# Scores of the first cross attention split into reduced-precision parts, and the delta rule's chunk matrices in quarters

### Which function is being tuned?

```python
# first cross attention: 16 heads of 64; keys and values from the 512 tokens and the 77 context rows
q = heads(ln(ln(x)) @ Wq);  k, v = heads(concat(ln_g(ln(x)), ln_g(ctx)) @ Wkv)   # kept in short
x = x + merge(softmax(q @ k.T * 64 ** -0.5) @ v) @ Wo

# delta rule: 16 heads of 8, for each token t
v_new = (v_t - einsum('bhd,bhdm->bhm', k_t, S)) * b_t
S = S + einsum('bhd,bhm->bhdm', k_t, v_new)
o_t = einsum('bhd,bhdm->bhm', q_t, S)
```

### Which lines change?

Queries and keys are kept as a rounded high part and a low part (F32R), and a score is high times high, high times low and low times high, summed in the bank; each is one pass of TensorE at reduced precision. The high parts also serve the maxima, in place of bf16 copies, except for the context's columns. The shift is written for two quarters of the rows for each head, so that two tiles' shifts use four quarters of the array. ScalarE keeps the values, VectorE forms the low parts, the reciprocal comes in halves, and GpSimd divides. In the delta rule the block matrices have 32 columns and lie in four quarters on the diagonal; a start and a carry are four small matmuls each, the carries follow six chunks behind the starts, and TensorE sums the last tokens' outputs in place of VectorE.

```diff
--- before.py
+++ after.py
@@ -503,18 +504,19 @@
...
-        keys, keys16 = sb("keys", [P, PAIRS, KEYS]), sb("keys16", [P, PAIRS, KEYS], BF16)
+        queries_high, queries_low = (sb("queries_" + part, [P, PAIRS, SEQ], F32R) for part in ("high", "low"))
+        keys_high, keys_low = (sb("keys_" + part, [P, PAIRS, KEYS], F32R) for part in ("high", "low"))
+        queries16, ctx_keys16 = sb("queries16", [P, PAIRS, SEQ], BF16), sb("ctx_keys16", [P, PAIRS, CTX], BF16)
         values = sb("values", [P, KT, PAIRS * P])
         probs = sb("probs", [P, 2, KT, 2, SEQ])
...
         shift, shift_t = sb("shift", [P, QT, P], BF16), sb("shift_t", [P, SEQ], BF16)
         ones, ones16 = sb("x0_ones", [P, DH0]), sb("x0_ones16", [P, P], BF16)
-        attended = sb("attended", [P, PAIRS, SEQ])
+        once16 = sb("x0_once16", [P, P], BF16)
         bank, sem = s.bank, s.sem
         k0 = s.ln_count
         s.ln_count += 5
...
+                def narrow_queries(b, n):
+                    pool.wait_ge(sem("act_kept"), act_kept[EACH * b + n + 1])
+                    at = slice(2 * n, 2 * n + 2)
+                    nc.gpsimd.tensor_copy(queries16[:, at, :], queries_high[:, at, :].bitcast(F32)
+                                          ).then_inc(sem("queries16_ready"), 1)
...
+                def divide(n):
+                    pool.wait_ge(sem("sums_inverted"), 2 * n + 2)
+                    pool.wait_ge(sem("out_kept"), n + 1)
+                    if n >= PAIRS:
+                        pool.wait_ge(sem("x0_projected"), 1)
+                    nc.gpsimd.tensor_tensor(attended(n % PAIRS), rows_of(weighed[:, n % 2, :]), rows_of(inverse[:, n % 2, :]),
+                                            ALU.mult).then_inc(sem("attended_ready"), 1)
@@ -671,14 +709,14 @@
                 def keep(x):
 
                     kind, n, slot = queue[x]
+                    dve.wait_ge(sem("act_kept"), act_kept[x + 1])
                     if kind == "q":
-                        dve.wait_ge(sem("act_kept"), act_kept[x + 1])
-                        v.tensor_copy(queries16[:, 2 * n:2 * n + 2, :], queries[:, 2 * n:2 * n + 2, :]
-                                      ).then_inc(sem("queries16_ready"), 1)
-                    elif kind == "v":
-                        dve.wait_ge(sem("projected"), x + 1)
-                        w = widths[n]
-                        v.tensor_copy(values[0:w, n, :], contiguous(slot, 2 * SEQ)[0:w, :]).then_inc(sem("dve_kept"), 1)
+                        v.scalar_tensor_tensor(queries_low[:, 2 * n:2 * n + 2, :], halves(slot), SCALE,
+                                               queries_high[:, 2 * n:2 * n + 2, :].bitcast(F32), ALU.mult, ALU.subtract
+                                               ).then_inc(sem("dve_kept"), 1)
+                    else:
+                        v.tensor_tensor(keys_low[:, n, :], contiguous(slot, KEYS), keys_high[:, n, :].bitcast(F32),
+                                        ALU.subtract).then_inc(sem("dve_kept"), 1)
@@ -692,27 +730,26 @@
                 def write_shift(n):
...
                     if n:
                         dve.wait_ge(sem("shift_turned"), n)
-                    v.tensor_reduce(shift[:, :, :].rearrange("p q (h c) -> p h q c", h=2)[:, :, :, 0],
-                                    peaks[:, :, :, :], AX.X, ALU.max, negate=True).then_inc(sem("shift_ready"), 1)
-
...
+                    rows = shift[:, :, :].rearrange("p q (h r c) -> p r h q c", h=2, r=2)
+                    for r in range(2):
+                        v.tensor_reduce(rows[:, r, :, :, 0], peaks[:, :, :, :], AX.X, ALU.max, negate=True
+                                        ).then_inc(sem("shift_ready"), 1)
+
+                def invert(n, half):
+
+                    at = slice(half * SEQ // 2, (half + 1) * SEQ // 2)
+                    if half == 0:
+                        dve.wait_ge(sem("sums_kept"), n + 1)
+                        if n >= 2:
+                            dve.wait_ge(sem("attended_ready"), n - 1)
+                    v.reciprocal(inverse[:, n % 2, at], sum_rows[:, at]).then_inc(sem("sums_inverted"), 1)
@@ -803,28 +847,30 @@
                 def score_max(n, r):
...
                     if r < QT:
                         for hh, at in enumerate(HEADS):
-                            ins = mm(bank[:, MAX + hh, :], queries16[at, j, r * P:(r + 1) * P],
-                                     keys16[at, j, 0:SEQ], start=True, stop=True)
+                            ins = mm(bank[:, MAX + hh, :], queries_high[at, j, r * P:(r + 1) * P],
+                                     keys_high[at, j, 0:SEQ], start=True, stop=True)
@@ -837,16 +883,28 @@
...
+                    tile = slice(kt * P, kt * P + w)
+                    for rows, columns in ((keys_high, queries_high), (keys_high, queries_low), (keys_low, queries_high)):
+                        for hh, at in enumerate(HEADS):
+                            mm(bank[0:w, at0 + hh, :], rows[at, j, tile], columns[at, j, :],
+                               start=rows is keys_high and columns is queries_high, stop=False)
+
+                def add_shift(n, first):
+
+                    pe.wait_ge(sem("shift_kept"), n + 1)
+                    for r in range(2):
+                        at0 = 2 * ((KT * n + first + r) % 2)
+                        for hh in range(2):
+                            at = QUARTERS[2 * hh + r]
+                            ins = mm(bank[:, at0 + hh, :], ones16[at, :], shift_t[at, :], start=False, stop=True)
+                        ins.then_inc(sem("scored"), 1)
+
+                def add_last_shift(n):
+
+                    kt = KT - 1
+                    w, at0 = widths[kt], 2 * ((KT * n + kt) % 2)
                     for hh, at in enumerate(HEADS):
-                        mm(bank[0:w, at0 + hh, :], keys[at, j, kt * P:kt * P + w], queries[at, j, :],
-                           start=True, stop=False)
-
@@ -885,20 +940,18 @@
                         score_max(n + 1, 0)
                     score(n, 0)
                     score(n, 1)
-                    add_shift(n, 0)
-                    add_shift(n, 1)
                     if not last:
                         score_max(n + 1, 1)
+                    add_shift(n, 0)
                     if not first:
                         weigh(n - 1, 4)
                     if not last:
                         score_max(n + 1, 2)
                     score(n, 2)
-                    add_shift(n, 2)
                     score(n, 3)
-                    add_shift(n, 3)
                     if not last:
                         score_max(n + 1, 3)
+                    add_shift(n, 2)
                     weigh(n, 0)
                     weigh(n, 1)
                     if not first:
@@ -906,7 +959,7 @@
                     if not last:
                         score_max(n + 1, 4)
                     score(n, 4)
-                    add_shift(n, 4)
+                    add_last_shift(n)
                     weigh(n, 2)
                     weigh(n, 3)
                     if not last:
@@ -1658,67 +1720,53 @@
...
+                def spread_n(part, b):
+
+                    d = slice(part * DH // 2, (part + 1) * DH // 2)
+                    shape = [P, DH // 2, CHUNKS, DH]
+                    v.tensor_tensor(apart_n[:, d, halves[b], :],
+                                    state[0][b][:, :, 0, d].rearrange("p i d -> p d i")[:, :, :, None]
+                                    .to_broadcast(shape), eye8[:, :, None, :].to_broadcast(shape), ALU.mult
+                                    ).then_inc(sem("n_apart"), 1)
+
+                def build_m(b):
+                    shape = [P, CHUNKS, QUARTER, DH]
+                    v.tensor_tensor(block_m[:, halves[b], :, :], state[0][b][:, :, 1:2, :].to_broadcast(shape),
+                                    near[:, :, :, :].to_broadcast(shape), ALU.mult).then_inc(sem("chunk_blocks"), 1)
 
@@ -1828,49 +1876,54 @@
...
                     group, part = divmod(token - GROUP - 2, GROUP)
-                    if 0 <= group < BEFORE // GROUP:
+                    if 0 <= group < CHUNK // GROUP - 2:
                         total(group, part)
 
+                for d in range(DH // 2):
+                    total(CHUNK // GROUP - 2, d)
                 pe.wait_ge(sem("row_sums_ready"), 1)
-                pe.wait_ge(sem("n_apart"), 1)
                 for d in range(DH):
+                    pe.wait_ge(sem("n_apart"), BATCH * (2 * d // DH + 1))
                     ins = mm(bank[:, 2, 0:(INST - 1) * DH], row_sums[:, d, :, :].bitcast(F32).rearrange("p h m -> p (h m)"),
                              apart_n[:, d, 0:INST - 1, :].rearrange("p i m -> p (i m)"),
                              start=d == 0, stop=d == DH - 1)
                 ins.then_inc(sem("n_turned"), 1)
...
+                def follow(c, b):
+
+                    n = b * CHUNKS + c
+                    pe.wait_ge(sem("start_ready"), BATCH * (c - 1) + b + 1)
```

(181 more changed lines are left out.)

80 lines of the change are left out of this document (28 added, 52 removed).

### What did one profiled run look like?

The page is one execution under the profiler, slowest core; times in us unless marked ns, Lnnn a source line. Parts: engine busy times, 40 slices in busy tenths (PEclk is TensorE's granted clock), DMA queues, the critical chain, the costliest instruction groups (busy, mean ns, idle before and its releaser), DMA issues. The chain is left out here.

```text
span 747.3 us, 8054 instructions
## 1 busy us (share of the span) xinstructions
PE 644.1 (86%) x2865; PEld 357.6 (48%) x2867; DVE 474.5 (63%) x808; ACT 268.8 (36%) x443; POOL 321.7 (43%) x269
## 2 busy tenths in 40 slices
PE   4539889989999798999787588889997987999997
PEld 2516433323334232333263355656775974858843
DVE  5673265776752757675588736899998633283790
ACT  2101425444453245445237156644432025440000
POOL 4400117767753186776400030049996000436880
PEclk8576899999999999999998678899999568599999
DMA  7000000000000000000000000000000004000000
GB/s 192 16 1 0 1 0 1 1 0 1 1 1 0 1 1 0 2 1 1 0 1 0 1 0 1 0 0 1 2 0 0 2 15 156 20 2 1 0 1 29
DMA packets 12510, 8.47 MB, mean 11 GB/s; under 512 B 4075, under 2 KB 11445, under 8 KB 12469
## 3 DMA queue, kind: packets, MB, share of 16 engines
q1 hardware_dynamic: 11045, 7.26, 3.5%
q10 hardware_dynamic: 1040, 0.52, 0.2%
q0 software_dynamic: 384, 0.17, 0.1%
HBM read 7.42 MB, written 0.52 MB: 11 GB/s over the span
## 5 line engine op out<-in xcount | busy, mean ns | idle before, releaser
L690 DVE TENSOR_REDUCE peaks<-bank 128x2 f32<-128x1024 f32 (+1 forms) x80 | 91.0, 1138 | 61.8 <-PE bank L815 39.1
L607 ACT ACTIVATE probs<-bank 128x1024 f32<-128x1024 f32 (+1 forms) x80 | 80.1, 1023 | 56.9 <-PE bank L849 56.0
L841 PE MATMUL bank<-queries,keys 64*128 64x512 f32 (+1 forms) x320 | 80.2, 595 | 0.0
L561 POOL TENSOR_TENSOR prob_sums<-prob_sums,probs 128x1024 f32<-128x1024 f32 x32 | 75.4, 2358 | 9.6 <-ACT probs L607 7.9
L861 PE MATMUL bank<-probs,values 128*64 128x512 f32 (+1 forms) x320 | 78.8, 607 | 0.0
L1412 POOL TENSOR_TENSOR dr_asked<-dr_state,queries 128x512 f32<-128x512 f32 x32 | 50.9, 1592 | 58.6 <-ACT dr_state L1518 58.3
L558 POOL TENSOR_TENSOR prob_sums<-probs 128x1024 f32<-128x1024 f32 x16 | 37.6, 2349 | 82.0 <-ACT probs L607 82.0
L705 DVE RECIPROCAL sum_inverse<-sum_rows 128x512 f32<-128x512 f32 x16 | 53.6, 3347 | 15.9 <-ACT sum_rows L619 15.9
L1813 PE MATMUL bank<-dr_xn,identity 128*128 128x256 f32 x128 | 41.4, 405 | 0.8 <-DVE dr_xn L1648 0.6
L1518 ACT ACTIVATE dr_state<-bank 128x256 f32<-128x256 f32 x64 | 24.6, 384 | 47.6 <-DVE dr_padded L1635 39.1
L1810 PE MATMUL bank<-dr_state,identity 128*128 128x256 f32 x128 | 38.9, 385 | 1.9 <-DVE queries L1618 1.0
(11 more groups left out here) (396 smaller groups left out, 1295.3 us busy)
## 6 DMA issues: line engine op xcount, KB each, us to landing
x_wkv<-in_L_xattn_Wkv SPq DMA_DIRECT2D x2, 512.0 KB, 6.5
rt_raw<-in_L_ffn_rt_gate SPq DMA_DIRECT2D x1, 1024.0 KB, 6.0
rt_raw<-in_L_ffn_rt_up SPq DMA_DIRECT2D x1, 1024.0 KB, 8.5
x_rows<-in_x ACTq DMA_DIRECT2D x1, 512.0 KB, 4.0
x_wq<-in_L_xattn_Wq SPq DMA_DIRECT2D x1, 512.0 KB, 3.8
x_wo<-in_L_xattn_Wo SPq DMA_DIRECT2D x1, 512.0 KB, 8.6
ffn_w<-in_L_ffn_w SPq DMA_DIRECT2D x2, 256.0 KB, 5.5
out<-out_rows SPq DMA_DIRECT2D x2, 256.0 KB, 2.6
```

What stands on the lines that cost most here:

```text
L561: s.pool(nc.gpsimd.tensor_tensor(total, total, probs[:, side, kt, :, :], ALU.add))
L607: a(probs[0:w, n % 2, kt, :, :], bank[0:w, at:at + 2, :], ACT.Exp).then_inc(sem("probs_ready"), 1)
L690: v.tensor_reduce(target, source, AX.X, ALU.max).then_inc(sem("max_taken"), 1)
L841: mm(bank[0:w, at0 + hh, :], keys[at, j, kt * P:kt * P + w], queries[at, j, :], start=True, stop=False)
```

### How fast was the old version?

| | |
|---|---|
| time, median of 3 runs | 748.05 us (747.83 to 749.99) |
| profiled execution, its own time | 749.03 us |
| its span | 747.3 us |
| PE busy | 644.1 us (86%), 2865 matmuls |
| DVE busy | 474.5 us (63%) |
| ACT busy | 268.8 us (36%) |
| POOL busy | 321.7 us (43%) |
| mean granted TensorE clock | 0.902 |

### What happened to the run time?

Change in run time: -3.1%.

| | before | after |
|---|---|---|
| time, median of 4 runs | 747.94 us (746.12 to 749.99) | 723.30 us (721.43 to 729.72) |
| profiled execution's own time | 749.03 us | 729.72 us |
| recurrence | 53.0 us | 53.4 us |
| first cross attention | 318.9 us | 308.8 us |
| feed-forward | 54.4 us | 55.8 us |

The ratio is 0.9686, 95% interval 0.9631 to 0.9741. The stages are those of the two profiled executions, each from one last addition to the residual to the next. The profiled execution of after was the longest of its kernel, so its stages add up to less than the gain of the medians.

A forecast was written before the change was run, and what follows sets the result against it. TensorE was taken to bound each cross-attention item, with GpSimd's 10.6 us as the next limit. 748 - 41 (sixteen items) + 3 (start and batch change) - 5 (delta rule) = 705 us, range 692 to 722.

The forecast's parts named there:

- the size of the scores' saving: Cross attention, one item: five score pairs fall from 4.9 us to 3.4 with three reduced-precision passes each, 1.5 us saved.
- The step on the shift: Cross attention: two tiles' shifts share their time on quarters of the rows, removing about two of five slots, 0.5 us an item.
- The step on the pauses: Cross attention: moving the projected waits (division to GpSimd, reciprocal in halves) shortens TensorE's pauses by 0.6 us an item.
- Sixteen items at the full period: Cross attention: 2.6 us saved in each of sixteen items gives 41 us; start and batch change give back 3 us.
- most of the delta rule's carry leaves the path: Delta rule: 13.0 us of carry matmuls, standing alone behind the chain of chunk starts, mostly vanish once interleaved with it.
- small matmuls lengthen each step: Delta rule: four times as many small matmuls lengthen each step of the chain, leaving a gain of 5 us net.
- The forecast's main rival: Cross attention: reduced-precision passes on row halves do not overlap, 2.8 us more an item, about 780 us; slower had 0.03.

### Why was the prediction right in direction and too large in size?

The kernel became faster, as forecast, by 24.6 us (0.9686, 0.9631 to 0.9741) and not by 43; 723.3 us lies just above the forecast's range of 692 to 722. **The main cause of the gain:** about half is the delta rule (187.1 to 175.7 us; with that part alone the kernel took 736.8 against 748.2 us, a gain known to some 5 us), half the cross attention, where an item (a pair of heads of one batch, sixteen in all) fell from 13.85 to 12.34 us. **The main cause of the miss:** the forecast had 11.3 us for the item; there two limits lie close together, TensorE's own work at about 12.07 us (the item with VectorE's maxima halved) and VectorE's chain of maxima at 12.34 us. The forecast expected 38 us of the cross attention, which gave about 13, and 5 of the delta rule, which gave about 11.5: the second miss hides part of the first, and that the total came so near the range is luck.

Each tile of keys has a score for either head (a pair), a shift added, its values weighed. An item's 13.85 and 12.34 us by distances between the starts of TensorE's matmuls, in us; the third column is the run in which the maxima were taken over half of the keys:

| | before | after | half maxima |
|---|---|---|---|
| scores, five tiles | 4.33 | 3.72 | 3.70 |
| shift added | 1.17 | 0.98 | 0.95 |
| maxima, five rounds | 1.23 | 1.67 | 1.49 |
| values weighed | 4.70 | 4.70 | 4.65 |
| sums spread, shift turned | 1.29 | 1.29 | 1.28 |
| pauses apart from these | 1.13 | none | none |

What is left of pauses after the change is short (0.27 us between the last two columns) and stands within the rows.

1. *Step that failed: the size of the scores' saving, 1.5 us an item.* The forecast divided the busy time of four full-precision pairs by four, 0.98 us. The busy time of a group holds the tail of its last matmul, which overlaps the next. Start to start a pair takes 0.86 us (148.97 to 150.69 us for two, in the kernel before), and three passes 0.75: 0.61 us saved over five tiles. With a full-precision matmul put back in place of the three passes the item took 12.76 us, 0.42 more. By the Trainium skill, page "FP8 and Floating Point Precision", section "TensorE Precision Notes", a true FP32 matmul takes four passes. The trace agrees: 0.86 is four times 0.215 us, and the shift, one bf16 pass of the same size, took 0.21 to 0.22. Three passes for four can save a quarter of a score at most.

2. *Missed: the maxima cost more.* The forecast let the change from bf16 to reduced precision cost the maxima nothing. Their rounds rose by 0.44 us an item. The reduced-precision weights load in 0.18 to 0.19 us a pair, the bf16 ones before in 0.10, and a round's load could only start when VectorE's reduction had ended. With the reductions shortened, 0.26 of the 0.44 remain; that the longer load makes these is argued, not tried.

3. *The step on the shift was too large*: 0.19 us saved, not 0.5. In the run with the shortened maxima, where the shift waits for no engine, four matmuls on quarters of the rows stand 0.33 us from the matmul before and 0.32 from the next; before, one on halves took 0.21 to 0.22 between scores. The Trainium skill, page "TensorEngine Tiling (Array Packing)", section "Key Properties", says that a change of the tiling mode drains TensorE. The distances agree, about 0.1 us a change.

4. *The step on the pauses was too small, but hid the next limit.* 1.13 us of pauses went, where 0.6 was forecast. The forecast took only GpSimd's 10.6 us as the next limit and left out the loop between TensorE and VectorE, which hand the scores for the maxima over through one buffer: reduction 1.23 us, hand-over and next matmul 0.59, so 1.82 a round, four rounds an item, all in the item's first half. Leaving out two of the three passes, 2.3 us of work, took only 0.47 us off the item. Halving the maxima took 0.27 off, both together 1.56 (10.78 us), and there GpSimd was busy for 10.54 us. So the loop and TensorE's work both held the item; that GpSimd, as forecast, holds it next is read from that share and was not tried.

5. *Sixteen items at the full period was too many.* In each batch the first two periods were 12.1 and 13.05 us before and fell by 0.63 and 0.71 only; five fell by 1.51. Two batches give 17.8 us, not 41. Of the rest of that profile, the change of batch cost 1.0 us, the last item and projection 3.2, and the stretch up to the first item 3.5. That last 3.5 varies with the execution: the first shift was kept at 113.7 us in that profile, at 111.0 in the run that changed only the order of the very last matmuls, and at 111.2 to 113.7 in the other runs of the new cross attention. The granted clock from 62 to 112 us was 0.82 in the late ones and 0.84 to 0.88 in the early ones, against 0.87 before.

6. *Right: most of the delta rule's carry leaves the path; wrong: that small matmuls lengthen each step.* The carry takes the start of each chunk of tokens into the chunk's outputs; the change cuts its 128x128 matmuls, and those of the chain from start to start, into four of 32x32. Before, 60 records of the carries ran 13.0 us alone, all of it at a granted clock of 0.50 (1.2 of 2.4 GHz), which held from 580.3 us of the span on; TensorE had been busy for 3.0 of the 3.9 us ahead of that. After, 240 take 6.4 us; about half of them run between the steps, the rest end 4.7 us behind the last step, 1.9 us of that a pause. A step of the chain of starts, with no carry in it, takes 0.53 to 0.64 us at a granted clock of 1.00, against about 0.8 before at 1.00 and 1.0 at 0.50 (13.3 us for fourteen): sixteen matmul records on four quarters take 0.3 us. From the last kept state to the last joined output the stretch fell from 34.6 to 22.1 us, where 5 us less were forecast. The clock fell after the change too, at 571.8 us, where TensorE had been busy for 2.1 of the chain's first 3.5 us; before, 23 us of the stretch ran at 0.50, after only 11, and what of the gain is clock and what is work was not tried apart.

7. *The forecast's main rival did not occur*: that reduced-precision passes on row halves do not overlap, which it priced at 780 us. They do overlap; a pair follows a pair after 0.23 us.

The cross attention's end, from the last exponential to the residual, grew from 12.1 to 15.9 us. Followed from step to step in the two traces, GpSimd's last addition starts 1.7 us later, behind a division of 1.3 us that VectorE made before; the last sums start another 2.0 us later, behind six of the projection's products; the last division takes 0.6 us more on GpSimd; and the last products give 0.5 back. That is read from the traces; only the order was tried: putting the last sums ahead of the six products did not shorten the end (16.5 us), since TensorE then stood idle, slowed, and had the six products still to do.

### What carries over to other kernels?

Price a matmul by the distance between starts in a steady stretch, not by a group's busy time divided by its count. Before counting on a shorter work term, add up every loop between engines that hands over through one buffer: here four reductions of 1.23 us, each with 0.59 us of hand-over, left the item 0.3 us above TensorE's own work. When a cut of one engine's work and a cut of another's each give little, try both together before calling either harmless. Read the granted clock beside every price: here the 13.0 us of carries had been measured at half the clock.

### What did the runs show of the hardware that was not expected?

In the run with the last sums moved ahead, TensorE stood idle for 3.2 us, the granted clock fell within that stretch from 1.00 to 0.50, and the next matmuls took nearly twice as long: 1.97 us for sums that took 1.08 at 1.00 in the changed kernel, where products of the projection had kept TensorE busy.

Sixteen records of 32x32 full-precision matmuls over four quarters, with 8 columns each, took 0.31 to 0.34 us; before, four records of 128x128 with 8 columns took 0.61, both at a granted clock of about 1.00.
